# Eighteen row tiles instead of twenty-eight ahead of batch 0, the other ten inside batch 0

### What is the reference?

```python
q = x @ Wq
xc = jnp.concatenate((mem, x), axis=1)              # 512 + 512 keys
k, v = jnp.split(xc @ Wkv, 2, axis=-1)              # then to 16 heads of 16
dots = jnp.einsum('bhid,bhjd->bhij', q, k) * scale
dots = jnp.where(mask, -jnp.inf, dots)              # j > i + 512 is masked
attn = jax.nn.softmax(dots, axis=-1)
out = jnp.einsum('bhij,bhjd->bhid', attn, v)
...
x = x + attention_1(layernorm(x), ctx) ; x = x + ffn_attention(layernorm(x))
```

### What was edited?

The stage ahead of batch 0 does 18 row tiles. The ten others are spread over batch 0 by a plan of its own, `S_AT_FIRST`: 20, 16, 16 and 18 row tiles in its four groups in place of 15 each. At the end of batch 0 the row tiles stand where they stood before, and the later batches keep their plan. The order of the two rings (`RING_D`, `CHAIN`) follows from the same functions.

```diff
-LEAD = 28
+FIRST_LEAD, LEAD = 18, 28
 S_PER_UNIT = (3, 2, 2, 2, 2, 2, 1, 1)
 TAIL = STILES - G * sum(S_PER_UNIT)
+S_AT_FIRST = (4, 3, 3, 3, 3, 2, 1, 1,
+              3, 3, 2, 2, 2, 2, 1, 1,
+              3, 3, 2, 2, 2, 2, 1, 1,
+              3, 3, 3, 2, 2, 2, 2, 1)
...
-def unit_tiles(u, more):
-    return row_tiles(LEAD + sum(S_PER_UNIT) * (u // JT) + sum(S_PER_UNIT[:u % JT]), S_PER_UNIT[u % JT], more)
+def unit_tiles(u, where):
+    plan = S_AT_FIRST if where == "first" else G * S_PER_UNIT
+    lead = FIRST_LEAD if where == "first" else LEAD
+    return row_tiles(lead + sum(plan[:u]), plan[u], where != "last")
...
-                for n in range(LEAD):
+                for n in range(FIRST_LEAD):
                     row_max(at0, (0, n))
...
-                        tiles_here = unit_tiles(u, more)
+                        tiles_here = unit_tiles(u, at[0])
...
-                for n in range(LEAD):
+                for n in range(FIRST_LEAD):
                     if n > 0:
                         for _ in range(2):
                             pe.matmul(ps_o[:, :], identb[0:SK, :], qs[0:SK, 0, 0:N], start=True, stop=True)
```

More of the change, by code:

```diff
@@ L116, in uses_d @@
     for u in range(UNITS):
-        s = [("s",) + n for n in unit_tiles(u, more)]
+        s = [("s",) + n for n in unit_tiles(u, where)]
         keys += s[:1]
@@ L162, in chain_steps @@
     for u in range(UNITS):
-        here = unit_tiles(u, more)
+        here = unit_tiles(u, where)
         for n in here[:1]:
@@ L218, in wait_free @@
             engine.wait_ge(emptied, self.count(at, key) - self.slots)
-RING_D = Ring(2, FRONT + [("s", 0, n) for n in range(LEAD)], uses_d(True, "first"), uses_d(True, "batch"),
+RING_D = Ring(2, FRONT + [("s", 0, n) for n in range(FIRST_LEAD)], uses_d(True, "first"), uses_d(True, "batch"),
               uses_d(False, "last"), route_uses(ROUTES["tail"].d))
@@ L1017, in attention @@
                             split_bias(BIAS_AT.index(u))
-                        here = unit_tiles(u, more)
+                        here = unit_tiles(u, at[0])
                         for tile in here[:1]:
```

### What did one profiled run look like?

The page is one execution under the profiler, slowest core; times in us unless marked ns, Lnnn a source line. Parts: engine busy times, 40 slices in busy tenths (PEclk is TensorE's granted clock), DMA queues, the critical chain, the costliest instruction groups (busy, mean ns, idle before and its releaser), DMA issues.

```text
span 1285.5 us, 22771 instructions
## 1 busy us (share of the span) xinstructions
PE 1185.5 (92%) x8371; PEld 638.8 (50%) x8371; DVE 865.1 (67%) x1382; ACT 702.4 (55%) x1490; POOL 502.5 (39%) x720
## 2 busy tenths in 40 slices
PE   6999998899899999999998999999988899989997
PEld 5433354335435433543354354335323477758887
DVE  5876776687687777777876877767762343337775
ACT  3066755565565656556655656555655155535553
POOL 1313112334135242414341352424253366667770
PEclk9999999899999999999999999999988899999999
DMA  4851661726045316515260553264021799973553
GB/s 125 111 166 34 79 165 62 123 38 176 26 75 108 131 33 79 152 50 75 38 182 20 76 109 130 62 81 125 18 85 74 301 339 335 305 232 110 177 169 98
DMA packets 125213, 156.75 MB, mean 122 GB/s; under 512 B 13648, under 2 KB 105904, under 8 KB 124720
## 3 DMA queue, kind: packets, MB, share of 16 engines
q1 hardware_dynamic: 114832, 128.69, 39.9%
q0 software_dynamic: 9216, 25.18, 6.7%
q10 hardware_dynamic: 1056, 1.44, 0.4%
HBM read 59.31 MB, written 57.93 MB: 91 GB/s over the span
## 4 chain that ended last, share of the span: by engine, by line
PE 65%; DVE 20%; ACT 6%; issue 4%; DMA 2%; SPq 2%; POOL 1%; ACTq 0%; POOLq 0%; DVEq 0%
PE ps_o L1151 12%; DVE rowmax L835 10%; PE ps_a L1133 9%; PE ps_d L324 7%; PE ps_d L1111 6%; PE ps L324 6%; PE ps_d L1113 3%; PE ps L1539 3%; PE ps_a L324 3%; PE ps L1548 3%; PE ps L1529 3%; DVE rest L869 2%; PE ps_d L331 2%; ACT shared L711 2%; SPq L468 2%
## 5 line engine op out<-in xcount | busy, mean ns | idle before, releaser
L711 ACT ACTIVATE shared<-ps_a 128x512 f32<-128x512 f32 (+1 forms) x1020 | 457.6, 521 | 213.2 <-PE ps_a L1133 207.6
L835 DVE TENSOR_REDUCE rowmax<-ps_d 128x1 f32<-128x640 f32 (+3 forms) x512 | 505.5, 1020 | 96.7 <-PE ps_d L1114 90.2
L1133 PE MATMUL ps_a<-qs,ks 98*128 98x512 bf16 (+1 forms) x1020 | 278.3, 345 | 7.0 <-ACT shared L711 6.5
L1151 PE MATMUL ps_o<-shared,v_sb 128*17 128x512 f32 (+3 forms) x2048 | 234.1, 526 | 8.9 <-ACT pv_sb L767 4.7
L1111 PE MATMUL ps_d<-ks,qs 96*128 96x512 bf16 x512 | 196.9, 385 | 36.6 <-DVE rowmax L835 20.8
L1133 PEld LDWEIGHTS ps_a<-qs,ks 98*128 98x128 bf16 x1020 | 78.2, 98 | 212.1 <-ACT shared L711 134.8
L1113 PE MATMUL ps_d<-ks,qs 96*128 96x128 bf16 (+3 forms) x512 | 152.8, 298 | 0.0
L646 POOL TENSOR_TENSOR carrier_p<-half 128x1 f32<-128x1 f32 x128 | 25.5, 199 | 325.1 <-ACT shared L711 325.1
L1114 PE MATMUL ps_d<-maskb,identb 128*128 128x128 bf16 x512 | 113.0, 221 | 0.0
L350 POOL DMA_INDIRECT sorted_in<-y,place x96 | 95.4, 994 | 43.5 <-issue 26.6
L1499 DVE COPY o_out<-ps 128x512 f32<-128x512 f32 (+1 forms) x71 | 45.5, 683 | 91.6 <-PE ps L1554 91.6
(11 more groups left out here) (179 smaller groups left out, 1678.9 us busy)
## 6 DMA issues: line engine op xcount, KB each, us to landing
ks<-work SPq DMA_DIRECT2D x189, 128.0 KB, 4.7
y_in<-sorted_in SPq DMA_DIRECT2D x70, 256.0 KB, 4.3
qs<-work SPq DMA_DIRECT2D x192, 64.0 KB, 4.3
sorted_in<-zeros SPq DMA_DIRECT2D x18, 512.0 KB, 4.1
sorted_in<-zeros SPq DMA_DIRECT2D x12, 640.0 KB, 6.4
sorted_out_q<-o_out SPq DMA_DIRECT2D x23, 256.0 KB, 4.1
sorted_out_k<-o_out SPq DMA_DIRECT2D x23, 256.0 KB, 4.0
sorted_out_v<-o_out SPq DMA_DIRECT2D x23, 256.0 KB, 3.4
```

Of the source, the lines that this page charges most:

```text
L711: act.activation(probs[:, u % 3, h, c:N], a_slot(own, ("e", u, h))[:, c:N], ACT.Exp, scale=SCALE1).then_inc(a_done, 1)
L835: dve.tensor_reduce(rowmax[:, h // HG, t, h % HG:h % HG + 1], s[:, 0:N + P * (t + 1)], AX.X, ALU.max, negate=True).then_inc(d_done, 1)
L1133: pe.matmul(s[:, c:N], ks[0:SK + 2, HG * g + h, tiles(jt)], qs[0:SK + 2, HG * g + h, c:N], start=True, stop=True).then_inc(a_full, 1)
L1151: mm = pe.matmul(ps_o[32 * h:32 * h + VW, c:N], v_sb[:, jt, HG * g + h, :], probs[:, u % 3, h, c:N], start=(jt == 0), stop=(jt == JT - 1))
```

### How fast was the old version?

| what | value |
|---|---|
| median of 3 runs | 1284.86 us |
| profiled execution, its own time | 1287.25 us |
| its span | 1285.5 us |
| busy, share of span: PE / DVE / ACT / POOL | 92% / 67% / 55% / 39% |
| chain that ended last, by engine: PE / DVE / ACT | 65% / 20% / 6% |
| chain that ended last: DVE rowmax L835 | 10% of the span |
| shortest median of SyncE's DMA groups on the page, issue to landing | 3.4 us (`sorted_out_v`, 256 KB) |

### What did the forecast say?

VectorE paces the stage ahead of batch 0, then the transfer of group 0's maxima ends last. A 5.6 us gain against a 5.5 us cost (3.3 plus 2.2) gave 1284.6 us, between 1280.0 and 1289.0.

### Faster or slower?

New time over old: 1.0061, so slower.

The changed kernel is slower: 1291.01 us against 1284.7 us, medians of eight runs each, a ratio of 1.0061 with a 95% interval of 1.0047 to 1.0076. The runs of the changed kernel lie further apart (1287.85 to 1295.98 us) than those of the kernel before (1282.23 to 1285.63 us).

What follows compares the result with a forecast made beforehand.

Steps and rivals of the forecast that it cites:

- the gain: Ahead of batch 0: group 0's maxima arrive last, near 59.5 us, so batch 0 begins at about 60 us, 5.6 us earlier.
- The landing: Ahead of batch 0: the second transfer of group 0's maxima takes 3.4 us to land, the page's shortest median.
- the cost of the five tiles in group 0: Group 0 of batch 0: VectorE's idle 4.8 us absorbs part of 5.1 us of added maxima; group grows 3.3 us.
- the clock: Head of batch 0: idle TensorE drops the clock to 0.50, losing about 3 us, 1287.6 us; slower overall had chance 0.28.
- the other groups: Batch 0 after group 0: five added tiles cost 0.43 to 1.02 us each, 2.2 us in all.

### Why was the prediction wrong, and where it was right?

The prediction was no change, 1284.6 us between 1280.0 and 1289.0 us, from a gain of 5.6 us ahead of batch 0 and a cost of 5.5 us inside it. The kernel took 1291.01 us against 1284.7 us, 0.61% more (0.47 to 0.76%).

**Right, its size in part by luck: the gain.** Batch 0 could begin about 5.6 us earlier and not 10, because the maxima of group 0 would arrive last. They did: the first key scores waited 3.37 us for that transfer, and batch 0's stream of key scores began at 59.70 us in place of 65.61 us, 5.91 us earlier. Two terms of that step were off and nearly cancelled. The landing was put at 3.4 us, the median of transfers of 256 KB; the second transfer of the maxima took 1.71 us and let TensorE go on at 57.85 us, not near 59.5 us. And only half a microsecond was left for the key scores of unit 0 that come between, which took 1.85 us.

**Wrong: the cost of the five tiles in group 0.** The step that failed was "I expect the group to grow by 3.3 us", reached by letting VectorE's idle time in group 0 take up a part of the added maxima. Group 0 is the first eight of the 32 units of batch 0; a unit is one block of key scores, some row tiles and one product with the values. Group 0, from its first key scores to the copy of its result, grew from 24.0 to 32.1 us, by 8.1 us. This is the main cause of the slower kernel: units 0 to 4, each with one tile more, gave back 8.0 us (2.91 us up to the product of unit 0, 1.4 us of it the clock's, and 5.06 us in units 1 to 4), more than the whole gain. With 14 dummy matmuls that kept the clock full, group 0 still grew by 6.7 us, twice what was forecast. The idle time was an average over 26 us, and little of it lay where the tiles went. A window of the kernel before over its units 2 to 4, which got three of the five tiles (busy us of PE, PEld, DVE, ACT, POOL, then clock, DMA share, GB/s) shows it:

```profile
70.95:79.48 8.53, 8.47 (x59) 2.90 (x58) 8.09 (x19) 6.33 (x14) 1.77 (x3) 1.00 0.63 222
```

VectorE was busy for 8.09 of 8.53 us there, and TensorE for 8.47. TensorE had no room in units 0 and 1 either: from the first key scores to the product of unit 4 it was busy for 13.77 of 13.87 us. The forecast for group 0 asked VectorE alone for room; the five tiles' own matmuls are about 2.2 us more on TensorE (an estimate, five times 0.43 us). To that come 3.3 us in which TensorE waited, in four of the five units, for a row maximum to free a slot of the scores; the kernel before has no such wait there. These parts and the clock's overlap in unit 0, and what is left of the 8.0 us was not taken apart. The runs showed how the wait for a slot comes about. A unit of two tiles fits the two slots in which VectorE reads the scores and takes 2.8 us. The third tile has to wait for the first tile's row maximum, and because this wait stands in TensorE's stream ahead of the product with the values and the next key scores, everything behind it waits too: 3.63 us. When TensorE did the product before the third tile, unit 2 fell to 3.16 us, with TensorE busy for all of it and VectorE for 3.11 us; when the first tile's maximum was cut to 128 columns it fell to 3.31 us; with the last tile's maximum cut in the same way it stayed at 3.62 us. So 0.3 to 0.5 of the 0.8 us that unit 2 grew is the wait for the slot, and the rest is the work of the tile itself. Up to the product of unit 5, moving the product was worth 1.1 us, with 2.4 us more of the low clock in that stretch; the next limits, TensorE's and VectorE's own work, are close behind. The Trainium skill, "TensorE: Matmul & The Clock Gate", section "Step-by-step: what each phase is for", says that matmuls stay in program order and only weight loads are pulled ahead; the traces agree, as the product starts right behind the third tile's scores, at 68.81 us behind 68.66 us in unit 1.

In units 3 and 4 (+2.00 and +1.39 us) two further things meet the same slots: the next batch's statistics, about 2 us of VectorE's queue, stand between the maxima of units 2 and 3, and the maxima of group 1 are now complete only in the unit that turns them. In the changed kernel the chain of waits lies with VectorE alone from 70.83 to 76.63 us, across the maxima of unit 2, the statistics and the first maximum of unit 3, so in unit 3 VectorE's work sets the pace. With the last maximum of each unit cut to 128 columns unit 3 fell by 0.9 us, and with the first one cut unit 4 fell by 1.2 us, where that tile is also the last of group 1, so that the turn of its maxima comes earlier too; how the rest of these two units divides was not tried.

**Half right: the clock.** It was named as the strongest way to a slower kernel, at about 3 us. The clock did fall, to 0.50, that is 1.2 GHz, for some 5 us behind the idle 3.4 us. With 14 dummy matmuls in that gap it stayed at 1.00, and the stretch up to the product of unit 0 took 4.07 us in place of 5.47 us. The cost was 1.4 us, half of what was named, and 0.2 us more ahead of that stretch; with the dummies the kernel still took 1290.57 us, a ratio of 1.0061 (1.0040 to 1.0081) to the kernel before, timed beside it at 1282.87 us. The Trainium skill, "TensorE: Matmul & The Clock Gate", section "Wait — 56ns, not 53.3ns?", gives starts 426.7 ns apart for matmuls of 512 columns at the low clock and 215.7 ns at the full one. The trace agrees: in the changed kernel such a matmul's follower started 0.43 us behind it at 60.51 us and 0.22 us behind it at 70.24 us.

**Too low as well: the other groups.** Their five tiles were put at 2.2 us, between 0.43 and 1.02 us each. In the two profiled executions they cost 4.0 us (1.62, 0.49 and 1.92 us in the three groups), 0.8 us each. The one in unit 9 cost most: it lies in the stretch where TensorE, ScalarE and VectorE hand the projections of the next batch to each other, and units 9 and 10 grew by 0.5 and 1.1 us.

The sum comes out as -5.91 + 2.91 + 5.06 + 0.10 + 4.03 = +6.19 us at the end of batch 0, and the medians differ by 6.3 us. What stays open is the part behind batch 0: there both kernels do the same work, but some stretches, among them the third groups of batch 1 and of batch 6, differ by up to 3.2 us between the profiled executions of the kernels tried, so that the two spans differ by 3.8 us and not by 6.2. That 6.19 us comes so near to the medians is therefore in part chance. What sets these stretches was not tried.

### What carries over to other kernels?

Idle time that is averaged over a stage is not room for work: look at the very units that would get the work, here 8.09 of 8.53 us busy where the average said 21.16 of 26. Ask the producer too: one that has no gap pays for the added tiles' own work. Count the buffer slots a unit uses: as long as its tiles fit them, the consumer's latency is hidden, and the first tile beyond them puts a wait into the producer's in-order stream, ahead of all that follows. Then move independent work of the producer in front of that tile, and before taking work out of a lead-in stage, ask which transfer ends last once it is shorter.

### What was not expected of the hardware?

An idle TensorE of 3.4 us before batch 0 was enough for the granted clock to fall to 0.50, and how long it stayed there differed: until about 63 us in the changed kernel, 64 us with the product moved and 69 us with the first maximum cut, in each case after TensorE had resumed at 56.4 to 57.9 us. With 21 row tiles ahead of batch 0 in place of 18, the clock fell to 0.50 as well where TensorE stood idle for 1.88 us in the fifth unit. The price was small beside that: in the changed kernel 1.4 us of time, and 0.2 us more ahead of the stream, for 5 us at the low clock. With the clock kept full TensorE waited 0.8 us for row maxima in unit 0, and with the low clock 1.0 us, so that wait stood at either level; whether it is what kept the price small was not tried.
